# Waits on TensorE's progress before GpSimd's gathers of tiles 1 to 7, in a four-block convolution network

**Profile.** How to read it: one execution, slowest core, us unless ns; L and a number is a source line. 1 busy time by engine, 2 the same in 40 slices (tenths; PEclk the granted TensorE clock), 3 DMA queues, 4 the chain that set the end, 5 groups by cost and what they waited for, 6 DMA issues and landing times.

```text
span 1188.1 us, 11289 instructions
## 1 busy us (share of the span) xinstructions
PE 891.3 (75%) x3582; PEld 532.4 (45%) x3582; DVE 633.2 (53%) x1269; ACT 488.0 (41%) x942; POOL 794.8 (67%) x1168
## 2 busy tenths in 40 slices
PE   4688989889799969997999799979988754321203
PEld 3565556546465645554555455545533311100000
DVE  5225436714784668467856766676548445212221
ACT  4015237363545545553546364726355423101000
POOL 3000000018887888788878887888789889888882
PEclk9589999789799989996999799969985855555555
DMA  3010010014322252234224322422242332323321
GB/s 145 1 36 1 1 36 1 1 27 82 45 40 58 46 99 40 56 64 79 40 52 96 48 40 56 80 46 46 47 64 39 60 65 39 64 44 64 43 44 31
DMA packets 31403, 58.43 MB, mean 49 GB/s; under 512 B 9696, under 2 KB 18800, under 8 KB 31088
## 3 DMA queue, kind: packets, MB, share of 16 engines
q0 software_dynamic: 18432, 37.79, 22.0%
q1 hardware_dynamic: 12912, 19.92, 4.9%
HBM read 48.88 MB, written 8.79 MB: 49 GB/s over the span
## 4 chain that ended last, share of the span: by engine, by line
PE 48%; POOL 24%; DVE 16%; issue 6%; ACT 4%; DMA 1%; POOLq 0%; DVEq 0%; SPq 0%; ACTq 0%
PE PD L313 20%; POOL G L299 19%; PE PC L451 4%; POOL wt L295 4%; PE PS L554 2%; PE PA L462 2%; PE PA L411 2%; DVE work L985 2%; PE PC L411 2%; DVE G L1080 2%; POOL wq L295 2%; PE PD L369 1%; DVE kvt L865 1%; PE PA L435 1%; PE PC L435 1%
## 5 line engine op out<-in xcount | busy, mean ns | idle before, releaser
L299 POOL DMA_INDIRECT G<-quad_table_odd,ix x288 | 309.0, 1073 | 43.6 <-issue 40.8
L299 POOL DMA_INDIRECT G<-quad_table,ix x288 | 299.7, 1041 | 43.7 <-issue 41.6
L313 PE MATMUL PD<-attn,c 128*128 128x512 f32 x864 | 261.2, 446 | 6.9 <-DVE attn L881 5.3
L295 POOL TENSOR_TENSOR wq<-ay,wt 128x1 f32<-128x1 f32 x288 | 89.3, 310 | 262.8 <-DMA quad_table<-work 257.6
L313 PEld LDWEIGHTS PD<-attn,c 128*128 128x128 f32 x864 | 169.3, 205 | 88.7 <-issue 42.8
L548 PE MATMUL PS<-wt,sm 128*96 128x128 f32 x192 | 39.2, 322 | 142.4 <-DVE sm L1086 141.9
L739 ACT ACTIVATE sT<-PS 96x384 f32<-96x384 f32 x64 | 31.0, 485 | 199.1 <-PE PS L548 198.6
L548 PEld LDWEIGHTS PS<-wt,sm 128*96 128x96 f32 x192 | 23.3, 146 | 173.8 <-issue 168.7
L295 POOL TENSOR_TENSOR wt<-ay,wt 128x1 f32<-128x1 f32 x288 | 85.2, 296 | 19.9 <-DMA quad_table_odd<-work 14.7
L713 ACT ACTIVATE S<-PT,bnb,bns 32x512 f32<-32x512 f32 x64 | 49.5, 773 | 84.0 <-PE PT L512 82.7
L1080 DVE TENSOR_TENSOR G<-G,wt 128x1152 f32<-128x1152 f32 x32 | 43.4, 1355 | 75.3 <-DMA G<-quad_table_odd,ix 75.1
(11 more groups left out here) (219 smaller groups left out, 1537.0 us busy)
## 6 DMA issues: line engine op xcount, KB each, us to landing
G<-quad_table,ix POOLq DMA_INDIRECT x288, 3.4
G<-quad_table_odd,ix POOLq DMA_INDIRECT x288, 3.4
xin<-in_x SPq DMA_DIRECT2D x8, 512.0 KB, 3.8
xres<-in_x SPq DMA_DIRECT2D x8, 512.0 KB, 5.2
out_x<-res SPq DMA_DIRECT2D x8, 512.0 KB, 3.6
quad_table<-work SPq DMA_DIRECT2D x4, 561.0 KB
quad_table_odd<-work SPq DMA_DIRECT2D x4, 561.0 KB
wt<-in_weights SPq DMA_DIRECT2D x1, 1334.0 KB, 6.6
```

The costliest lines, as they stand in the source:

```text
L295: m = nc.gpsimd.tensor_tensor(wq[b % 2][:, t, k, 3:4], ay[b % 2][:, 1, t, k:k + 1], wt1[b % 2][:, t, 2 * k + 1:2 * k + 2], ALU.mult)
L299: pool.indirect_dma_start(G[:, t, k, :], None, tables[b % 2], bass.IndirectOffsetOnAxis(ap=ix[b % 2][:, NT * t + k:NT * t + k + 1], axis=0 ...
L313: m = mm(out, lhsT(i), rhs(j), start=start and n == 0, stop=stop and n == 2)
```

**Timings so far.**

| | before |
|---|---|
| median of three runs | 1182.17 us (1180.96 to 1185.52) |
| the profiled execution | 1189.95 us, its span 1188.1 us |
| TensorE matmul busy | 891.3 us, 75% |
| GpSimd busy | 794.8 us, 67% |
| VectorE busy | 633.2 us, 53% |
| ScalarE busy | 488.0 us, 41% |
| mean granted TensorE clock | 0.811 of full |
| GpSimd waiting for a table, image 0 left out | 23.1 us in five waits |
| chain that ended last, by engine | PE 48%, POOL 24%, DVE 16% |

**Task.**

```python
x = _L0_conv_ref(x, ...)   # linear attention, then two dense 3x3 convolutions
x = _L1_conv_ref(x, ...)   # three dilated convolutions, softmax attention over 1024 pixels
x = _L2_conv_ref(x, ...)   # group norm, projection, row and column scans, resize
x = _L3_conv_ref(x, ...)   # 1x1, deformable 3x3, 1x1

def _dcn(h, woff, boff, w2, b2):
    off = conv3x3(h, woff) + boff
    y = off[:, :18].reshape(B, 9, 2, H, W)[:, :, 0] + base_y     # where each of 9 taps is read
    x = off[:, :18].reshape(B, 9, 2, H, W)[:, :, 1] + base_x
    samp = _bilinear(h, y, x) * sigmoid(off[:, 18:])             # four neighbours, weighted
    return jnp.einsum('bckhw,ock->bohw', samp, w2) + b2
```

**Patch.** GpSimd waits, before the gathers of each of tiles 1 to 7, for a count on a semaphore that TensorE raises. For image b the counts belong to: tile 1, the output projection of image b + 1's attention; tile 2, the fourth key product of image b + 3; tile 3, the second dilated convolution of image b + 2; tile 4, its third tap sum; tile 5, its scores of six tiles; tile 6, the first weighting of its attention; tile 7, the fifth. All but the last fall into iteration b + 3, the last into iteration b + 4. Where the image that is waited for does not exist, nothing is waited for.

```diff
+            def gate(b, t):
+                last = {1: b + 1, 2: b + 3}.get(t, b + 2)
+                if t == 0 or last >= B:
+                    return
+                name, value = {1: ("co_ps", 2 * b + 4), 2: ("kvt_ps", T * (b + 3) + 4), 3: ("tap_ps", 3 * b + 8),
+                               4: ("f_ps", 3 * b + 9), 5: ("s_ps", 2 * T * (b + 2) + 12), 6: ("st_ps", 2 * T * (b + 2) + 2),
+                               7: ("st_ps", 2 * T * (b + 2) + 10)}[t]
+                pool.wait_ge(S[name], value)
+
             def indices(b, _):
                 wait(pool, "table_in", 16 * b + 16)
                 wait(pool, "ix_sb", b + 1)
                 wait(pool, "wq_sb", 3 * b + 3)
                 for t in range(T):
+                    gate(b, t)
                     wait(pool, "sm_sb", T * (b - 1) + t + 1)
                     for k in range(NT):
```

**Effect.** New time over old: 1.0090, so slower.

| | after | ratio to before (95% interval) |
|---|---|---|
| median of eleven runs | 1194.42 us (1188.22 to 1197.28) | 1.0090 (1.0064 to 1.0116) |
| the profiled execution | 1196.89 us, its span 1195.1 us | |

Eleven runs of the kernel before, made beside these, have a median of 1182.17 us (1178.48 to 1190.48). The medians lie 12.3 us apart; the ratio, which is also that of the two means (1193.7 over 1183.0 us), puts the cost of the change at 0.9%.

A forecast was written before the change was run, and what follows sets the result against it. TensorE's program paces the kernel up to the seventh iteration; from image 5 on GpSimd alone sets the end. Tile 5's 15.1 us delay less 5.7 us slack gives 9.4, about +9 us at the end: 1191 us, range 1183 to 1198.

The forecast's parts named there:

- GpSimd's gathers alone set the end from image 5 on: GpSimd, images 5 to 7: gathers run without a pause to 1164.35 us; only image 5's start or slower gathers move the end.
- Tile 4 starts when the third tap sum ends, 782.46 us, and tile 5 at 802.66: Image 4's added waits: tile 4 held 7.8 us, tile 5 held 15.1 us, which contains the first delay.
- Tiles 5 to 7 take 42.5 us, so image 5 starts at 845.2, 9.4 us late: End of image 4: 15.1 us delay less 5.7 us of slack puts image 5's start at 845.2 instead of 835.78.
- The time behind it is kept: From image 5's start to the last gather: the 328.6 us stay, so the end comes 9 us later.
- a few microseconds either way: GpSimd instructions, some slower than their kind (1.08 us against 0.21): moving them can shift the time by this much.
- The delays of earlier images do not add up: Images before 4: they lose the same way, but each is held by the same place in TensorE's program.
- TensorE does not notice: TensorE's program: samples of the held images are read late enough that it should not be delayed.
- the way to no slowdown: While GpSimd is held, six TensorE iterations run 1.5 us faster, gate opens 9 us earlier: 1182 us; within 0.5% given 23%.
- 1191 us: Whole kernel: forecast time, range 1183 to 1198 us; slower by over 0.5% given 70%.

**Why the prediction was right.**

The main cause of the loss is one of the 42 added waits. Ahead of tile 5 of image 4 GpSimd was held until TensorE had done the scores of six tiles, so it started that tile at 802.28 us instead of 787.52; it had only 5.7 us of slack behind it, its wait for image 5's table; and from image 5's start to the last gather it has no slack at all. With that one wait alone the kernel was slower by 0.76% (0.53% to 1.00%), with the other 41 and without it by 0.16% (-0.08% to 0.41%), and with the whole change by 0.90% (0.64% to 1.16%).

- *GpSimd's gathers alone set the end from image 5 on.* They did: from the start of image 5 to the last gather it took 328.6 us before and 326.1 after, and between 325.6 and 326.9 in three kernels with other choices of the waits. With that one wait alone, tied to a later place in TensorE's program, the held tile started 12.4 us later than with it at its own place, and the last gather came 10.6 us later.
- *Tile 4 starts when the third tap sum ends, 782.46 us, and tile 5 at 802.66.* Measured 782.11 and 802.28. For tile 4 the way there was another: GpSimd waited only 0.57 us on the tap sum, because images 0 to 3, held at their own tiles, had already handed down a start of image 4 that was 7.7 us late. It makes little difference, as tile 5's wait covers both. The other waits of image 4 and all of images 5 and 6 found their counts reached, as forecast.
- *Tiles 5 to 7 take 42.5 us, so image 5 starts at 845.2, 9.4 us late.* They took 44.2 us, and image 5 started at 846.50, 10.7 us late.
- *The time behind it is kept.* It shrank by 2.5 us in the trace, so that the last gather came 8.3 us late where 9 was forecast. That the sum came so close is in part luck, as this miss and the one before it have opposite signs. Both lie in GpSimd's own busy time: the same instructions took 1.8 us more at the end of image 4, and in the three images behind it 290.6 us in all instead of 293.0. Every instruction that took clearly longer than its usual time overlapped one of VectorE's, and the times over the usual ones account for both differences within 0.1 us; but the kernel before was traced once, in one of its slower executions, so that the second miss may belong to that execution and not to the change. The prediction had given this "a few microseconds either way".
- *The delays of earlier images do not add up.* They don't: the 41 others, with 24.6 us of waiting, cost 0.16%. These 24.6 us took the place of 23.1 us of waiting for tables.
- *TensorE does not notice.* The three places in its program lie within 0.5 us of where they were. So the way to no slowdown, iterations shorter by 1.5 us each while GpSimd is held, did not come: the place that releases tile 5 came 0.46 us earlier, and the first gather was 0.52 us earlier already.
- *1191 us.* The median is 1194.42; the ratio over the median of before, 1182.17 us, gives 1192.8 us (1189.7 to 1195.9), all inside the forecast range of 1183 to 1198. The trace shows +8.3 us at the last gather and the ratio +10.6 us. The profiled execution of the kernel before took 1189.95 us, 7.8 more than its median, that of the changed kernel 2.5 more, so the trace is likely to show too small a difference; one execution of each is too few to say more.

**What to carry to other kernels.**

Before a wait is added to an engine, find the last stretch in which that engine has slack. Waits ahead of it first use up the slack: here 41 waits of 24.6 us in all took the place of 23.1 us of other waiting and cost 0.16%. They don't add up from image to image when each hangs on the progress of the same other engine (here TensorE's program). One wait just ahead of a stretch without slack, less the slack that is left behind it, goes to the end almost one for one, even if its engine is busy for only two thirds of the span. Tying an engine's tiles to places in another's program does not pace it when these places come in an uneven order of time and the work between them fills the iteration already: the places for tiles 4 to 7 of image 4 lie 20.2, 9.0 and 14.5 us apart, where a tile takes GpSimd 13 to 15 us, and in the kernel before, image 3's gathers ran for 111.9 us and the next image's began 115.6 us after its own, which leaves no room for a wait of 7 us ahead of the sixth of eight tiles.

**What the runs showed of the hardware.**

GpSimd's instructions took longer while some of VectorE's ran, and VectorE's large multiplies did not take longer by GpSimd's. Timeline of VectorE in the changed kernel, two samples (start us, us, engine, line, work):

```profile
811.97 1.35 DVE L1090 TENSOR_TENSOR G<-G,wq 128x1152 f32<-128x1152 f32 x1
...
814.52 1.35 DVE L1090 TENSOR_TENSOR G<-G,wq 128x1152 f32<-128x1152 f32 x1
```

and of GpSimd at the same time:

```profile
812.42 0.94 POOL L305 TENSOR_TENSOR wq<-ay,wt 128x1 f32<-128x1 f32 x1
813.52 1.45 POOL L309 DMA_INDIRECT G<-quad_table,ix  x1 [0.15 <-issue]
814.99 0.93 POOL L305 TENSOR_TENSOR wq<-ay,wt 128x1 f32<-128x1 f32 x1
```

A multiply of one column takes 0.19 to 0.21 us alone; these took 0.94 and 0.93 and ended at 813.36 and 815.92, within 0.05 us of the ends of VectorE's multiplies (813.32 and 815.87), which took their usual 1.35 us. In the whole of this trace 46 of GpSimd's multiplies began well inside one of these 64 multiplies of VectorE (more than 0.25 us ahead of its end); all 46 ended 0.03 to 0.06 us behind it, and all 64 took 1.35 to 1.38 us, though 61 of them began while GpSimd was at an instruction. The gather in the same stretch took 1.45 us instead of 0.98. The Trainium skill, page "SBUF — State Buffer", section "SBUF: two separate sides", says that the two engines share a pair of ports that is an exclusive lock, and that a VectorE instruction with two inputs in SBUF takes it against a GpSimd instruction that reads SBUF. By that rule the small multiply would end when VectorE's ends, and the trace agrees, at 813.36 and 815.92.

For this kernel the excess can be counted. Taking 0.20 us as the usual time of a multiply and 0.98 us as that of a gather, 31 of image 5's 144 instructions were over by more than 0.1 us in the kernel before, by 16.6 us together, and 28 by 13.2 us in the changed one, and each of them overlapped an instruction of VectorE. The 3.4 us between the two sums are the difference of 101.4 and 98.0 us of busy time. That GpSimd's later start made it is not shown: in three kernels with other choices of the waits the sum was 12.4 to 13.3 us, with image 5 starting 578 to 594 us behind image 0 (574.5 before, 585.7 changed).

The stretch ahead of the first gather varied by 6 us among kernels that are alike up to there, and the mean granted TensorE clock of the first 255 us with it: first gather at 261.29 us with 0.86 in the kernel before, 260.77 with 0.87 in the changed one, 258.41 with 0.88 with the one wait alone, 255.28 with 0.90 when that wait hung on a later place, and 255.29 with 0.91 with all waits but that one. What made the clock differ is not shown. Single profiles are therefore best compared from a common mark in the program.
